# A graph layer's output stage with the aggregate weights held stationary, its bias on GpSimd, and a last chunk with its own comparison tile and bank

### What is the reference?

```python
h = relu(layernorm(x))                                   # x: 12500 x 64
msg = gelu(concat(h[src], edge_attr_16) @ W1 + b1)       # per edge
msg = msg @ W2 + b2
agg = segment_sum(msg, dst, 12500)
u = concat(h, agg) @ W3 + b3
u = (u - mean(u)) * rsqrt(var(u) + 1e-6) * ln_scale + ln_bias
out = x + gelu(u) + h
```

### What does the change do?

The products of the tail are turned round: `w_agg`, padded with zeros to two halves of [65, 128], is stationary, and 500 columns of `sums` move through it (8 j in a group, even and odd j on either half of the partitions, in one bank). ScalarE copies each result to SBUF, and TensorE turns it back, two j at a time, into a bank from which VectorE adds it to `y`. The blocks have 32, 32, 24 and 12 j instead of 20 each. The bias of the first three blocks is added by GpSimd, and the scale row and the reciprocal deviations lie in PSUM. The last chunk's one-hot goes to a tile of its own (`last_hot`), built one chunk earlier, and its product to a bank of its own (`ps_last`); both VectorE's work on it and the loads of its table entries move ahead of the wait for the chunk before.

```diff
 UNITS = 2
-UPDS = 3
+QUADS = [(0, 4), (4, 8), (8, 11), (11, 13)]
 BANK = 512
...
         w2b = sb("w2b", [H, H + 1])
-        w_agg = sb("w_agg", [H + 1, H])
+        w_agg = sb("w_agg", [H + 1, 2, 2 * H])
         wsum = sb("wsum", [P, 4])
...
         big = sb("big", [P, RAW * T * H // 2 + NCH])
-        agg_in = sums[:, 0:N].rearrange("k (p j) -> k j p", p=NP)
         raw_sq = big[:, 0:RAW * T * H // 2]
...
         q_blk = h_blk[0:NP, 1, :]
-        y_blk = [raw[0:NP, 0:FJ * H], raw[0:NP, FJ * H:2 * FJ * H], big[0:NP, 0:FJ * H],
-                 h_blk[0:NP].rearrange("p s n -> p (s n)"), region[0:NP, 0:FJ * H]]
+        QJ = 8
+        GROUPS = QUADS[-1][1]
+        q_cols = [min((g + 1) * QJ, NJ) // 2 - g * QJ // 2 for g in range(GROUPS)]
+        y_js = [(lo * QJ, min(hi * QJ, NJ)) for lo, hi in QUADS]
+        YB = len(QUADS)
+        h_flat = h_blk[:].rearrange("p s n -> p (s n)")
+        y_home = [raw, big, region, h_flat]
+        y_blk = [y_home[i][0:NP, 0:(hi - lo) * H] for i, (lo, hi) in enumerate(y_js)]
+        LATE = 2
+        last_hot = h_flat[:, (y_js[-1][1] - y_js[-1][0]) * H:(y_js[-1][1] - y_js[-1][0]) * H + T * W].rearrange(
+            "p (t w) -> p t w", w=W)
+        y_sq = region[0:NP, 4096:4096 + 4 * QJ * H]
+        yT = [region[:, 6144 + n * BANK:6144 + (n + 1) * BANK] for n in range(3)]
+        sums_v = sums[:, 0:N].rearrange("k (p q two) -> k two q p", p=NP, two=2)
         RAW_PAIRS = [(q, min(2 * H, (T - 2 * q) * H)) for q in range((T + 1) // 2)]
...
         ps_dense = [bank(5), bank(6), bank(5), bank(6), bank(7)]
-        ps_upd = [bank(b, 2) for b in (0, 2, 5)]
+        ps_last = bank(6)
+        ps_yT = [bank(0), bank(1)]
+        ps_y = [bank(2), bank(3), bank(5)]
+        ps_scale = bank(4)[0:NP, 2 * W:2 * W + H]
+        ps_rstd = bank(4)[0:NP, 2 * W + H:2 * W + H + NJ]
...
                 for lo, hi in parts:
-                    sp.dma_start(y_blk[i][lo:hi, :], q_dram[lo:hi, final_cols(i)]).then_inc(landed, 16)
+                    sp.dma_start(y_blk[i][lo:hi, :], q_dram[lo:hi, y_cols(i)]).then_inc(landed, 16)
...
             sp.wait_ge(burst_done, STEPS * DENSE)
-            load_q(FB - 1, last_q_back)
+            load_q(LATE, last_q_back)
...
+            def shift(i):
+                lo, hi = y_js[i]
+                pool.wait_ge(normed, 2 * i + 2)
+                nc.gpsimd.tensor_tensor(by_node(y_blk[i]), by_node(y_blk[i]), over_j(bias_row[:], hi - lo),
+                                        ALU.add).then_inc(shifted, 1)
+            def add_to_out(i):
+                pool.wait_ge(gelu_ready, i + 1)
+                nc.gpsimd.dma_start(out_v[:, y_cols(i)], y_blk[i], accum_op=ALU.add).then_inc(out_stored, 16)
             pool.wait_ge(r_stored, 32)
-            for i in range(FB):
-                pool.wait_ge(gelu_ready, i + 1)
-                nc.gpsimd.dma_start(out_v[:, final_cols(i)], y_blk[i], accum_op=ALU.add).then_inc(out_stored, 16)
-            pool.wait_ge(out_stored, 16 * FB)
+            shift(0)
+            shift(1)
+            add_to_out(0)
+            shift(2)
+            for i in range(1, YB):
+                add_to_out(i)
+            pool.wait_ge(out_stored, 16 * YB)
...
             act.wait_ge(wagg_ready, 1)
-            nc.scalar.copy(w_agg[:], ps_wagg[0:H + 1, 0:H]).then_inc(wagg_copied, 1)
-            act.wait_ge(consts, 9)
+            act.wait_ge(consts, 10)
+            for n in range(2):
+                nc.scalar.copy(w_agg[:, n, n * H:(n + 1) * H], ps_wagg[0:H + 1, 0:H]).then_inc(wagg_copied, 1)
+            act.wait_ge(consts, 10)
             act.wait_ge(range_step, 2)
...
             nc.scalar.copy(ps_width, width[:]).then_inc(tables_copied, 1)
+            nc.scalar.copy(ps_scale, scale_row[:]).then_inc(tables_copied, 1)
...
-            def gelu(i):
-                act.wait_ge(shifted, i + 1)
-                nc.scalar.activation(y_blk[i], y_blk[i], ACT.Gelu_apprx_tanh).then_inc(gelu_ready, 1)
-            for i in range(FB):
-                act.wait_ge(y_ready, (i + 1) * UNITS)
+            def copy_yT(g):
+                act.wait_ge(yT_ready, g + 1)
+                if g >= 3:
+                    act.wait_ge(upd_ready, g - 2)
+                n = q_cols[g] * NP
+                nc.scalar.copy(yT[g % 3][:, 0:n], ps_yT[g % 2][:, 0:n]).then_inc(yT_copied, 1)
+            def square(i):
+                lo, hi = y_js[i]
+                act.wait_ge(y_ready, QUADS[i][1])
                 if i:
                     act.wait_ge(var2_ready, i)
-                nc.scalar.activation(sq[:], y_blk[i], ACT.Square).then_inc(y_squared, 1)
+                nc.scalar.activation(y_sq[:, 0:(hi - lo) * H], y_blk[i], ACT.Square).then_inc(y_squared, 1)
+            def root(i):
+                js = slice(*y_js[i])
                 act.wait_ge(var2_ready, i + 1)
-                js = slice(i * FJ, (i + 1) * FJ)
                 nc.scalar.activation(std[:, js], var[:, js], ACT.Sqrt, bias=eps[0:NP, 1:2],
                                      scale=1.0 / H).then_inc(std2_ready, 1)
-                if i:
-                    gelu(i - 1)
-            gelu(FB - 1)
+            def gelu(i):
+                if i < YB - 1:
+                    act.wait_ge(shifted, i + 1)
+                else:
+                    act.wait_ge(last_shifted, 1)
+                nc.scalar.activation(y_blk[i], y_blk[i], ACT.Gelu_apprx_tanh).then_inc(gelu_ready, 1)
+            for n in range(0, 6):
+                copy_yT(n)
+            square(0)
+            copy_yT(6)
+            root(0)
+            for n in range(7, 10):
+                copy_yT(n)
+            square(1)
+            copy_yT(10)
+            root(1)
+            for n in range(11, 13):
+                copy_yT(n)
+            square(2)
+            root(2)
+            gelu(0)
+            square(3)
+            root(3)
+            for n in range(1, 4):
+                gelu(n)
...
             super_round(S - 1, last=True)
-            windows(0, FINAL, load_first(FINAL), load_end(FINAL))
-            def updates(g):
-                if g >= UPDS:
-                    pe.wait_ge(y_ready, g - UPDS + 1)
-                for j in range(UNIT):
-                    last = nc.tensor.matmul(ps_upd[g % UPDS][0:NP, j * H:(j + 1) * H], agg_in[:, g * UNIT + j, :],
-                                            w_agg[:], start=True, stop=True)
+            first, end = load_first(FINAL), load_end(FINAL)
+            pe.wait_ge(msg_ready, FINAL + 1)
+            pe.wait_ge(last_hot_ready, 1)
+            for t in range(T):
+                last = nc.tensor.matmul(ps_last[0:H + 1, 0:W], msg[:, 0, t, :], last_hot[:, t, :],
+                                        start=(t == 0), stop=(t == T - 1))
+            last.then_inc(seg_ready, 1)
+            with pe.If(end > first + 1):
+                windows(0, FINAL, first + 1, end)
+            pe.nop(nofuse=True)
+            def products_of(g):
+                if g >= 2:
+                    pe.wait_ge(yT_copied, g - 1)
+                for n in range(2):
+                    last = nc.tensor.matmul(ps_yT[g % 2][:, 0:q_cols[g] * NP], w_agg[:, n, :],
+                                            sums_v[:, n, g * (QJ // 2):g * (QJ // 2) + q_cols[g], :],
+                                            start=(n == 0), stop=(n == 1))
+                last.then_inc(yT_ready, 1)
+            def turn_back(g):
+                pe.wait_ge(yT_copied, g + 1)
+                if g >= 3:
+                    pe.wait_ge(y_ready, g - 2)
+                for q in range(q_cols[g]):
+                    last = nc.tensor.transpose(ps_y[g % 3][0:NP, q * 2 * H:(q + 1) * 2 * H],
+                                               yT[g % 3][:, q * NP:(q + 1) * NP], ident[:])
                 last.then_inc(upd_ready, 1)
             pe.wait_ge(sums_whole, 1)
-            for g in range(FB * UNITS):
-                updates(g)
+            products_of(0)
+            products_of(1)
+            for g in range(GROUPS):
+                turn_back(g)
+                if g + 2 < GROUPS:
+                    products_of(g + 2)
...
                     one_hot(rel_c)
+                    if last and p + 1 == SUPER:
+                        last_one_hot()
+                        super_argument(s, d, c, super_place(p))
+                        pick(s + 1, T - 1)
+                        dense_argument(s + 1, FINAL, 0)
+                        last_base, last_end = load_base(FINAL), load_end(FINAL)
                     if d is None:
...
                     move(rel_c, first)
-                    if last and p + 1 == SUPER:
-                        pick(s + 1, T - 1)
-                        dense_argument(s + 1, FINAL, 0)
                     add_window(base, 0, first)
                     more_windows(rel_c, first, base, end)
+                if last:
+                    last_windows(end, last_base, last_end)
+            last_rel = rel[:, FINAL * T:(FINAL + 1) * T]
+            def last_one_hot():
```

(106 more changed lines are left out.)

### What did one profiled run look like?

How to read it: one execution, slowest core, us unless ns; L and a number is a source line. 1 busy time by engine, 2 the same in 40 slices (tenths; PEclk the granted TensorE clock), 3 DMA queues, 4 the chain that set the end, 5 groups by cost and what they waited for, 6 DMA issues and landing times.

```text
span 3692.7 us, 67371 instructions
## 1 busy us (share of the span) xinstructions
PE 3178.3 (86%) x17646; PEld 1709.7 (46%) x18002; DVE 1785.9 (48%) x3851; ACT 503.0 (14%) x1294; POOL 2738.5 (74%) x2895
## 2 busy tenths in 40 slices
PE   2556788989998989898999999999999998989896
PEld 2444444444444444444444444444444444445445
DVE  5533344444544445454545454544444545445445
ACT  3321111111111111111111111111111111111112
POOL 7777777777777777777777777777777777777771
PEclk8555699999999999999999999999999999999995
DMA  7222311111111111111111111111111111111112
GB/s 213 70 64 55 72 42 37 41 38 41 38 40 39 40 38 41 38 38 41 38 41 38 41 38 41 38 41 38 41 38 41 39 40 39 41 38 41 38 36 45
DMA packets 177938, 171.56 MB, mean 46 GB/s; under 512 B 60287, under 2 KB 116943, under 8 KB 177286
## 3 DMA queue, kind: packets, MB, share of 16 engines
q0 software_dynamic: 92560, 97.43, 14.2%
q1 hardware_dynamic: 85107, 71.80, 7.0%
HBM read 152.78 MB, written 16.21 MB: 46 GB/s over the span
## 4 chain that ended last, share of the span: by engine, by line
POOL 68%; issue 25%; DMA 2%; PE 2%; DVE 1%; POOLq 1%; ACT 0%; DVEq 0%; ACTq 0%
POOL rows L508 67%; DMA rows<-table,idx 2%; POOL raw L497 1%; PE psum L854 1%; DMA raw<-in_x,side_all 0%; POOLq L505 0%; POOLq L513 0%; PE psum L793 0%; DVE rows L984 0%; ACT msg L594 0%; POOLq L506 0%; ACT idx L597 0%; PE psum L774 0%; DVE raw_total L944 0%; DVE dst_all L963 0%
## 5 line engine op out<-in xcount | busy, mean ns | idle before, releaser
L508 POOL DMA_INDIRECT rows<-table,idx x2820 | 2677.3, 949 | 859.6 <-issue 849.6
L793 PE MATMUL psum<-region 128*128 128x512 bf16 x9590 | 2211.7, 385 | 29.1 <-issue 19.6
L793 PEld LDWEIGHTS psum<-region 128*128 128x128 bf16 x9945 | 967.9, 99 | 1264.3 <-issue 201.2
L774 PE MATMUL psum<-hot,msg 128*65 128x64 f32 x6250 | 518.8, 234 | 323.0 <-DVE hot L991 315.4
L774 PEld LDWEIGHTS psum<-hot,msg 128*65 128x65 f32 x6250 | 474.7, 147 | 532.1 <-DVE hot L991 467.3
L991 DVE TENSOR_TENSOR hot<-dst_all,psum 128x320 f32<-128x320 f32 x625 | 304.6, 487 | 742.1 <-issue 742.1
L984 DVE TENSOR_TENSOR rows<-rows,psum 128x320 f32<-128x320 f32 x564 | 274.0, 486 | 785.5 <-DMA rows<-table,idx 767.6
L594 ACT ACTIVATE msg<-rows 128x320 f32<-128x320 f32 x564 | 265.4, 471 | 2832.0 <-DVE rows L984 2828.4
L1062 DVE TENSOR_TENSOR region<-region,psum 128x896 bf16<-128x896 int32 x510 | 517.4, 1014 | 6.5
L734 PE MATMUL psum<-w_edge,edge 81*128 81x320 f32 x1128 | 465.9, 497 | 50.9 <-issue 50.7
L734 PEld LDWEIGHTS psum<-w_edge,edge 81*128 81x128 f32 x1128 | 184.2, 205 | 60.2 <-issue 60.0
(11 more groups left out here) (135 smaller groups left out, 516.1 us busy)
## 6 DMA issues: line engine op xcount, KB each, us to landing
rows<-table,idx POOLq DMA_INDIRECT x2820
edge<-in_edge_t SPq DMA_DIRECT2D x564, 40.0 KB
region<-in_side_row SPq DMA_DIRECT2D x51, 256.0 KB
region<-in_side_row SPq DMA_DIRECT2D x51, 64.0 KB, 2.9
hT_dram<-hT SPq DMA_DIRECT2D x10, 312.5 KB, 3.1
hT<-hT_dram SPq DMA_DIRECT2D x10, 312.5 KB
region<-table SPq DMA_DIRECT2D x6, 512.0 KB, 3.7
region<-in_x SPq DMA_DIRECT2D x5, 600.0 KB
```

The source lines that it names most:

```text
L508: nc.gpsimd.indirect_dma_start(out=rows[:, k, t * H:(t + 1) * H], out_offset=None, in_=table[0:N, :], in_offset=bass.IndirectOffsetOnAxis( ...
L774: last = nc.tensor.matmul(ps_seg[0:H + 1, 0:W], msg[:, at, t, :], hot[:, t, :], start=(t == 0), stop=(t == T - 1))
L793: last = nc.tensor.matmul(ps_dense[t][:, 0:G * H], lane_hot[half][:, a - lo, :], lanes[:, a, piece, :], start=(a == 0 and piece == 0), sto ...
```

### How fast was the old version?

| | |
|---|---|
| time before, median of three | 3694.82 us (3693.14 to 3697.91) |
| profiled execution, its own time | 3694.53 us |
| its span in the trace | 3692.7 us |
| PE / DVE / ACT / POOL busy | 86% / 48% / 14% / 74% |
| PE, last two of the 40 slices | 9 and 6 tenths |
| granted TensorE clock, last two slices | 0.9 and 0.5 |

### What was expected?

GpSimd and its fetched data bound the kernel until the last indirect load, unchanged; then VectorE was to pace the tail. Savings of 3.7 us before the tail and 5 in it gave about -9 us: 3686 us, range 3678 to 3701.

### Did it help?

Run time stayed within half a per cent, up by 0.5%.

| | before | after |
|---|---|---|
| median of six | 3694.56 us | 3713.01 us |
| ratio | | 1.005 (95% interval 1.004 to 1.006, some 15 to 22 us) |
| span of the profiled execution | 3692.7 us | 3712.6 us |

The account below looks back on a forecast made before the run.

Parts of the forecast that it names:

- The last chunk: Before the tail: of the 9.0 us from the last argument to the first tail product, 3.7 us go.
- TensorE at 28 us: In the tail: TensorE would need 28 us at full clock, 54 at half, against 46 before.
- 0.85 ns a column: Tail's long rows: cost per column and record with 500 columns in a row, some 21 us; a 320-column pair gave 1.2.
- I expect the long rows to get full clock: Tail products on TensorE: expected to run at full clock, where the old half products ran at 0.50.
- counter-case: Tail: clock stays at half, TensorE ends at 54 instead of 46 us, giving 3704 us; slower had chance 0.19.
- The rest of the sum: Whole end: 3.7 us saved before the tail, tail from 72.4 to 67 us, about -9 us in all.
- VectorE setting the pace: Tail, with TensorE at full clock: VectorE's work near 32 us, 36 with waits; last store issued near 53 us.
- late first gelu: Behind VectorE's work: the first block's gelu, among the last blocks' work put at 2 to 5 us together.
- 2 to 5 us forecast: After VectorE's 36 us: last two blocks' sums, root, table change, late gelu, factors and GpSimd's third-block bias.
- The forecast was 2 us more: Last store: stores queue, so landing takes about 8 instead of 6 us.

### Why was the prediction wrong?

The prediction was 3686 us, 9 us faster; measured were 18.5 us slower. The table has stretches of the profiled executions, in us, from the issue of GpSimd's last indirect load. "Old products" is the changed kernel with the old form of the tail's products put back, "first block early" the changed kernel with the first block's gelu and store moved ahead of work on later blocks, and "both" has the two edits together.

| stretch | before | after | old products | first block early | both |
|---|---|---|---|---|---|
| last load to first tail product | 11.5 | 8.6 | 8.5 | 8.3 | 8.4 |
| TensorE's tail work | 46.1 | 54.6 | 46.1 | 54.7 | 46.1 |
| its end to the last store's issue | 13.9 | 20.3 | 17.9 | 17.1 | 14.6 |
| that issue to the end | 12.4 | 18.8 | 18.7 | 18.6 | 18.7 |
| sum | 83.9 | 102.4 | 91.2 | 98.7 | 87.8 |

**The main cause is the new form of the products.** With the old form alone put back, and all else as changed, the kernel took 3701.57 us: 7.6 us over the kernel before instead of 18.5. TensorE's part was 46.1 us again instead of 54.6, and ScalarE, free of the copies, was done 2.4 us sooner behind it.

Where the 8.5 us of TensorE come from can be worked out from the traces. Both forms read the 12,500 columns of `sums`, neighbours 400 bytes apart, twice, once for each of the two records of a float32 product: the old one as 200 stationary operands of 125 columns, whose weight loads were busy in 45.73 of 46 us, the new one as moving operands. For the 25,000 column reads that is 1.84 ns each before and 1.75 after, so the long rows take about 44 us and save 2; the 50 turnings, four in 0.83 us (3625.95 to 3626.78 in the trace after), come on top with some 10.5 us. Whether this read also bounds the old form was not tested.

**The last chunk: right in kind.** Moving its comparison and its product ahead of the waits was to give 3.7 us and gave 2.9, 8.6 instead of 11.5 us between the last load and the first tail product.

**TensorE at 28 us: the step that failed.** The prediction gave the long rows 21 us (12,500 columns, two records each, 0.85 ns a column and record) and the turnings 7, both at full clock; TensorE took 54.6 us. "I expect the long rows to get full clock" was wrong, and 0.85 ns a column would have been wrong even at full clock. Two bounds lay over each other:

- The clock. It was 1.00 until 3619, had fallen to 0.50 by 3620, about a microsecond into the products, and stayed there while TensorE worked without a gap to 3673.47. Why it fell just then was not tested; TensorE had been busy in only 0.74 of the 2 us before 3619. The prediction had seen the same in the kernel before (46 us of unbroken work at 0.50) and kept it for its counter-case. The Trainium skill, "TensorE: Matmul & The Clock Gate", Part 1, says that sustained activity releases the clock; a TensorE whose records show it busy all the time did not get it here. With four bf16 products of 512 columns added to each group, the clock did rise to 1.00 for stretches of some 10 us. With neighbouring columns and nothing added the float32 stream stayed at 0.50 too, so the stride is not what held the clock down. The added products differ from the tail's in type and also in rows, 128 against 65; which of the two counts was not tested.
- The read. The moving operand takes columns 100 apart, 400 bytes in float32. In the kernel with the added products, four such records took 3.51 us at a granted clock of 0.50 and 3.50 at 1.00: 0.88 us for 500 columns at either. With neighbouring columns, in kernels that give the aggregate term to other nodes and so only measure the read, they took 3.33 us at 0.50 and 1.69 at 1.00. This agrees with the Trainium skill, "SBUF — State Buffer", in the section on Door 1, where each access that crosses to another 16-byte line pays a penalty; it gives no size for it on TensorE, the runs do: 1.75 ns a column and record against 0.84 at full clock. Only this one stride was run.

Either cure alone does little: neighbouring columns alone gave 2.7 us, and the added products alone cost 15 us. The two together were 31.5 us below the added products alone, and within 2 us of the kernel before, with 44 added products between the groups (four in 0.91 us, 10 us in all). Less these 10 us, TensorE's 37.5 us there are about the 28 that the prediction had. The price of 0.85 at full clock was right for a product that this kernel did not have: it came from a product of 320 neighbouring columns in the bf16-filled main loop.

The rest of the sum was near. An estimate from the stretches: 8.6 us to the first product, TensorE's 28, and the 20.7 and 18.6 us behind it that the kernel with both cures showed are 76 us, 8 under the 83.9 of before. With the last store 53 us after the tail's start, as the prediction had it with VectorE setting the pace, it is 80 us, 4 under. By this estimate TensorE's term decides the sign.

**The counter-case: right in kind, too small.** The prediction's other side, a clock that stays at half, had TensorE at 54 us (its own terms, 42 for the rows and 13.5 for the turnings, add up to 55) and the time at 3704. TensorE took 54.6 us, so that was right, in part by luck: the stride, which it left out, costs only 5% at half clock (3.51 against 3.33 us for four records). The 3704 leave about 5 us for the blocks behind TensorE (+8 - 3.7 + 5 = +9); they cost 13 us more:

- Between TensorE's end and the last store 6.5 us came on. The first block's gelu stood on ScalarE behind the third block's root, with a table load of its own. Moved behind the second square, with its store ahead of the second bias, it took 4.1 us off the change, and 3.2 us off this stretch. The prediction had named this "late first gelu" and priced it inside 53 us.
- GpSimd's bias of the third block took 3.43 us for 1536 columns, 2.2 ns a column, where VectorE pays 1.17, and it is on the path: the third block's gelu starts at 3691.30, right behind it, and the last block's gelu follows that. It lies inside the 2 to 5 us forecast. The Trainium skill, "GPSIMD Engine Reference", section 3.1, has 4497 ns for 2048 float32 columns; 4.50 and 4.59 us were measured here. VectorE's last bias took 2.17 us for 768 columns, 0.9 us at its usual 1.17 ns: it started at 3689.91 and ended 0.8 us after GpSimd's bias did at 3691.27. The scale before it, with its factor in PSUM, took 0.95 us under the same GpSimd instruction. That agrees with the shared port pair of "SBUF — State Buffer" in the Trainium skill, section "two separate sides": an operation with two SBUF inputs waits for GpSimd.
- From the last store's issue to the end 18.8 us passed instead of 12.4. The forecast was 2 us more, it was 6.4. The second block's store waits on GpSimd's queue behind the third block's bias, so the last three stores, 2.1 MB, leave within 2.6 us and are bound by the DMA engines (share 0.97 to 1.01, 159 to 188 GB/s). Before, the last store was 0.63 MB, issued 3.6 us behind one of the same size that was still landing, and landed 6.3 us after its issue. That the early store of the first block left this stretch at 18.6 us shows that the last three stores make it.

With both the old products and the early first block the kernel is still 4.3 us over the one before; its table column shows the 6.3 us of the queued stores and 0.7 us ahead of them, against 3.1 us won in front. That the block sizes and GpSimd's bias cause this is read from the traces and not shown by a run: none had the old blocks or the bias on VectorE.

### What carries over to other kernels?

Price a matrix product by the operand as it will be read, in the stage where it will run: the stride of the moving operand and the clock there can each cap it, and removing one cap shows only the next. A stretch of unbroken work at the lower clock is evidence that this kind of work does not raise it, and a forecast that needs the higher clock needs a row for it. When the last blocks' sizes or order change, add up the bytes of the stores that leave together, because the last one lands behind all of them.

### What did the runs show of the hardware?

- A float32 product whose moving columns lie 400 bytes apart took 0.88 us a record of 500 columns at a granted clock of 0.50 and of 1.00 alike. With neighbouring columns it took 0.83 and 0.42 us.
- Float32 products of 500 columns kept TensorE busy for over 50 us at a granted clock of 0.50, strided or not; four bf16 products of 512 columns after every four of them brought it to 1.00, steadily (3622 to 3652) only where the float32 ones read neighbouring columns.
- A VectorE add with two SBUF inputs of 768 columns took 2.17 us while GpSimd added in SBUF, and ended 0.8 us behind it; a multiply of the same size with its factor in PSUM took 0.95 us under the same GpSimd instruction.
